# Cross-attention and FFN: split fp32r products, a scaled P, and the second half's queries and maxima moved ahead

## What was changed

The maximum pass becomes one fp32r matmul for a tile and a group, against keys laid out block-diagonally (kbd), with four banks in turn. Queries and keys are split into an fp32r part and an fp32r remainder, and the scores are the sum of three products of these. The FFN's operands V1, U2, the scaled P and H are split likewise; hidden units are taken in pairs of chunks, and each fp32 matmul of the hidden and the down step becomes three fp32r matmuls. V1 and U2 are split by ScalarE and GpSimd during attention, H by ScalarE (first half's upper part) and VectorE. The diagonal matrices go; a small matmul spreads rstd over the partitions and P is multiplied by it. On TensorE, the second half's queries and maxima stand ahead of the first half's products with V, and all products with V of the second half follow its scores and the first half's turn back. The projections, the products with V and ones, the turns, the first matmul of the FFN (U1) and its last (V2) keep fp32 operands.

```diff
             def max_pass(half, g):
                 n = G * half + g
-                pe.wait_ge(q_done, n + 1)
+                pe.wait_ge(q_hi, n + 1)
                 if n == 0:
-                    pe.wait_ge(kf_done, 1)
-                if g:
-                    pe.wait_ge(max_done, n)
-                elif half:
+                    pe.wait_ge(kbd_dve, 2)
+                    pe.wait_ge(kbd_act, 2)
+                if half == 1 and g == 0:
                     pe.wait_ge(exp_done, G)
                 for k in range(2):
-                    t = 2 * half + k
-                    for j in range(J):
-                        rows_j = slice(HD * j, HD * (j + 1))
-                        mm = pe.matmul(quad[:, j, N * k:N * (k + 1)], q[rows_j, g, P * t:P * (t + 1)], kf[rows_j, g, :],
-                                       start=True, stop=True)
-                mm.then_inc(max_full, 1)
+                    t, s = 2 * half + k, 2 * g + k
+                    if s >= 4:
+                        pe.wait_ge(max_done, 2 * G * half + s - 3)
+                    pe.matmul(max_bank[s % 4][:, 0:J * N], qh[:, g, tile_cols(t)], kbd[:, g, :],
+                              start=True, stop=True).then_inc(max_full, 1)
 
...
-            def scores(half, g):
-                n = G * half + g
-                if g:
-                    pe.wait_ge(exp_done, n)
-                else:
+            def scores(half, pair):
+                if half or pair:
+                    pe.wait_ge(exp_done, G * half + 2 * pair)
+                if pair == 0:
                     pe.wait_ge(mt_done, half + 1)
-                if n == 0:
+                    pe.wait_ge(q_lo, G * half + G)
+                if half == 0 and pair == 0:
                     pe.wait_ge(select_done, 1)
-                for j in range(J):
-                    rows_j = slice(HD * j, HD * (j + 1))
-                    pe.matmul(quad[0:N, j, 0:TH], kf[rows_j, g, :], q[rows_j, g, half_cols(half)], start=True, stop=False)
-                for j in range(J):
-                    rows_j = slice(HD * j, HD * (j + 1))
-                    mm = pe.matmul(quad[0:N, j, 0:TH], select[rows_j, g, :], mneg_t[rows_j, half_cols(half)],
-                                   start=False, stop=True)
+                    pe.wait_ge(kl_done, 1)
+                tokens = half_cols(half)
+                for i in range(2):
+                    g = 2 * pair + i
+                    at = slice(TH * i, TH * (i + 1))
+                    for j in range(J):
+                        r = slice(HD * j, HD * (j + 1))
+                        pe.matmul(quad[0:N, j, at], kbd[r, g, N * j:N * (j + 1)], qh[r, g, tokens], start=True, stop=False)
+                    for j in range(J):
+                        r = slice(HD * j, HD * (j + 1))
+                        pe.matmul(quad[0:N, j, at], kl[r, g, :], qh[r, g, tokens], start=False, stop=False)
+                    for j in range(J):
+                        r = slice(HD * j, HD * (j + 1))
+                        pe.matmul(quad[0:N, j, at], kbd[r, g, N * j:N * (j + 1)], ql[r, g, tokens], start=False, stop=False)
+                    for j in range(J):
+                        r = slice(HD * j, HD * (j + 1))
+                        mm = pe.matmul(quad[0:N, j, at], select[r, g, :], mneg_t[r, tokens], start=False, stop=True)
                 mm.then_inc(sc_full, 1)
...
+            def turn_back(t):
+                half, k = divmod(t, 2)
+                pe.wait_ge(x1_done, t + 1)
+                if t == 0:
+                    pe.wait_ge(rinv_done, 2)
+                for c in range(DC):
+                    mm = pe.transpose(back_bank[half][k][:, P * c:P * (c + 1)], x1[:, t, P * c:P * (c + 1)], ident[:])
+                mm.then_inc(back_full, 1)
...
+            def spread_rstd(half):
+                pe.wait_ge(ln2_rstd, half + 1)
+                for k in range(2):
+                    t = 2 * half + k
+                    mm = pe.matmul(rsb_bank[half][:, P * k:P * (k + 1)], rs2[:, t:t + 1].to_broadcast([P, P]), ident[:],
+                                   start=True, stop=True)
+                mm.then_inc(rsb_full, 1)
...
+            def hidden(half, pair):
+                n = FP * half + pair
+                if pair == 0:
+                    pe.wait_ge(mid_hi, half + 1)
                 if n == 0:
+                    pe.wait_ge(v1_lo, 4)
+                if n == 1:
+                    pe.wait_ge(q_lo, 2 * G)
+                if n == 2:
+                    pe.wait_ge(mid_done, 1)
                 if n >= RING:
+                    pe.wait_ge(gelu_done, 2 * (n + 1 - RING))
+                for i in range(2):
+                    cols = slice(P * (2 * pair + i), P * (2 * pair + i + 1))
+                    o = h_bank[n % RING][:, TH * i:TH * (i + 1)]
+                    pe.matmul(o, v1s[:, 0, cols], mid[:, 0, half_cols(half)], start=True, stop=False)
+                    pe.matmul(o, v1s[:, 1, cols], mid[:, 0, half_cols(half)], start=False, stop=False)
+                    if pair == 0:
+                        pe.wait_ge(mid_done, half + 1)
+                    mm = pe.matmul(o, v1s[:, 0, cols], mid[:, 1, half_cols(half)], start=False, stop=True)
+                mm.then_inc(h_full, 1)
+
+            def down2(half, pair):
+                n = FP * half + pair
+                if half == 0:
+                    pe.wait_ge(h_hi_act, pair + 1)
+                else:
+                    pe.wait_ge(h_hi_dve, pair + 1)
                 if n == 0:
+                    pe.wait_ge(u2_lo, 4)
+                o = u2_bank[half][:, 0:TH]
+                for i in range(2):
+                    f = 2 * pair + i
+                    for part in range(2):
+                        pe.matmul(o, u2s[:, part, f, :], hs[:, n % HOLD, 0, TH * i:TH * (i + 1)],
+                                  start=(f == 0 and part == 0), stop=False)
+                pe.wait_ge(h_lo, n + 1)
+                for i in range(2):
+                    f = 2 * pair + i
+                    mm = pe.matmul(o, u2s[:, 0, f, :], hs[:, n % HOLD, 1, TH * i:TH * (i + 1)],
+                                   start=False, stop=(f == FC - 1))
+                mm.then_inc(h_used, 1)
...
             scores(0, 0)
             project_q(1, 0)
             scores(0, 1)
+            mean_u1()
             project_q(1, 1)
-            scores(0, 2)
             project_q(1, 2)
-            scores(0, 3)
+            max_pass(1, 0)
+            max_pass(1, 1)
             project_q(1, 3)
-            mean_u1()
+            max_pass(1, 2)
             weights_values(0, 0)
+            max_pass(1, 3)
             weights_values(0, 1)
-            max_pass(1, 0)
             weights_values(0, 2)
-            max_pass(1, 1)
             weights_values(0, 3)
-            max_pass(1, 2)
-            max_pass(1, 3)
-            turn_y(0)
             turn_max(1)
             scores(1, 0)
+            turn_y(0)
             scores(1, 1)
-            weights_values(1, 0)
-            scores(1, 2)
-            weights_values(1, 1)
-            scores(1, 3)
             turn_back(0)
-            weights_values(1, 2)
+            turn_back(1)
             down1(0)
-            weights_values(1, 3)
+            spread_rstd(0)
+            for g in range(G):
+                weights_values(1, g)
+            hidden(0, 0)
+            hidden(0, 1)
+            hidden(0, 2)
             turn_y(1)
-            for f in range(RING):
-                hidden(0, f)
-            for f in range(FC):
-                down2(0, f)
-                if f == 7:
-                    turn_back(1)
-                if f == 10:
+            for pair in range(FP):
+                down2(0, pair)
+                if pair + RING < FP:
+                    hidden(0, pair + RING)
+                if pair == 3:
+                    turn_back(2)
+                if pair == 4:
+                    turn_back(3)
+                if pair == 5:
                     down1(1)
-                if f + RING < FC:
-                    hidden(0, f + RING)
-                else:
-                    hidden(1, f + RING - FC)
-            for f in range(FC):
-                down2(1, f)
-                if f == 3:
+                    spread_rstd(1)
+            for pair in range(RING):
+                hidden(1, pair)
+            for pair in range(FP):
+                down2(1, pair)
+                if pair == 1:
                     up2(0)
-                if f + RING < FC:
-                    hidden(1, f + RING)
-            up2(1)
+                    up2(1)
+                if pair + RING < FP:
+                    hidden(1, pair + RING)
+            up2(2)
+            up2(3)
...
+            def turned_back(t):
+                half, k = divmod(t, 2)
+                act.wait_ge(back_full, t + 1)
+                act.activation(x1t[:, :, tile_cols(t)], back_bank[half][k][:].rearrange("p (c t) -> p c t", c=DC),
```

(257 more changed lines are left out.)

268 lines of the change are left out of this document (118 added, 150 removed).

## The computation

```python
xn = layernorm(layernorm(x)) * norm_g + norm_b       # x: (2, 2048, 512)
cn = layernorm(ctx) * tnorm_g + tnorm_b              # ctx: (2, 77, 384)
q, k, v = xn @ Wq + bq, cn @ Wk + bk, cn @ Wv + bv   # 16 heads of 32
w = softmax(q @ k.T / sqrt(32))                      # for each head, over 77 keys
x = x + w @ v
P = layernorm(x) @ U1                                # 512 -> 128
H = gelu(P @ V1 + b1)                                # 128 -> 2048
x = x + (H @ U2) @ V2 + b2                           # 2048 -> 128 -> 512
```

## The kernel as it stood

| | |
|---|---|
| time, median of 3 runs (lowest to highest) | 122.26 us (122.17 to 122.5) |
| the profiled execution: time, span of its slowest core | 122.79 us, 121.0 us |
| spans of the eight cores | 111.8 to 121.0 us |
| busy: TensorE matmul, weight load | 104.4 us (86%), 76.6 us (63%) |
| busy: VectorE, ScalarE, GpSimd | 39.6, 37.7, 11.2 us |
| chain that ended last, by engine | PE 79%, DVE 8%, issue 4%, ACT 4%, DMA 2% |
| mean granted TensorE clock, slowest core | 0.854 |

### One profiled run, no edit

The page is one execution under the profiler, slowest core; times in us unless marked ns, Lnnn a source line. Parts: engine busy times, 40 slices in busy tenths (PEclk is TensorE's granted clock), DMA queues, the critical chain, the costliest instruction groups (busy, mean ns, idle before and its releaser), DMA issues.

```text
span 121.0 us, 2010 instructions; the slowest of 8 cores (111.8 to 121.0 us)
## 1 busy us (share of the span) xinstructions
PE 104.4 (86%) x705; PEld 76.6 (63%) x705; DVE 39.6 (33%) x86; ACT 37.7 (31%) x67; POOL 11.2 (9%) x26
## 2 busy tenths in 40 slices
PE   3979999399999969557599599979999999999970
PEld 3969977274477745346333395657898888688720
DVE  0744124654310023532965002159632101310032
ACT  4053111312165411100333650015616255255400
POOL 5240000110000000000054000000730000000000
PEclk9999999955999999955555555599998999999999
DMA  2899989910000000000000000000000000040004
GB/s 54 200 300 324 320 268 405 351 49 0 0 5 0 0 0 0 5 0 0 0 0 8 0 0 0 0 0 5 0 0 0 0 0 0 5 173 0 0 0 173
DMA packets 3352, 8.01 MB, mean 66 GB/s; under 512 B 502, under 2 KB 579, under 8 KB 3088
## 3 DMA queue, kind: packets, MB, share of 16 engines
q1 hardware_dynamic: 3344, 7.90, 20.0%
HBM read 6.85 MB, written 1.05 MB: 65 GB/s over the span
## 4 chain that ended last, share of the span: by engine, by line
PE 79%; DVE 8%; issue 4%; ACT 4%; DMA 2%; POOL 0%; DVEq 0%; ACTq 0%; POOLq 0%
PE quad L340 12%; PE bank L225 11%; PE quad L348 6%; PE bank L348 6%; PE quad L262 6%; PE quad L242 5%; PE bank L284 4%; PE bank L290 4%; PE bank L204 3%; PE quad L319 3%; PE quad L327 3%; DVE mneg L545 2%; PE bank L358 2%; PE bank L196 2%; PE bank L305 2%
## 5 line engine op out<-in xcount | busy, mean ns | idle before, releaser
L461 ACT ACTIVATE h<-quad,vec 128x256 f32<-128x256 f32 x32 | 15.0, 474 | 16.5 <-PE quad L340 16.5
L340 PE MATMUL quad<-mid,v 128*128 128x256 f32 x64 | 18.9, 383 | 0.0
L225 PE MATMUL bank<-xt,wq 128*128 128x256 f32 x64 | 15.6, 389 | 0.0
L454 ACT ACTIVATE w<-quad 77x1024 f32<-77x1024 f32 x8 | 8.2, 1020 | 20.7 <-PE quad L265 20.7
L340 PEld LDWEIGHTS quad<-mid,v 128*128 128x128 f32 x64 | 12.1, 192 | 2.0 <-issue 0.5
L225 PEld LDWEIGHTS bank<-xt,wq 128*128 128x128 f32 x64 | 11.6, 190 | 2.5 <-issue 1.1
L545 DVE TENSOR_REDUCE mneg<-quad 128x4 f32<-128x308 f32 x16 | 6.9, 475 | 11.9 <-PE quad L242 11.9
L348 PE MATMUL quad<-h,u 128*128 128x256 f32 x32 | 9.7, 386 | 0.0
L348 PE MATMUL bank<-h,u 128*128 128x256 f32 x32 | 9.3, 381 | 0.0
L262 PE MATMUL quad<-q,kf 32*77 32x256 f32 x64 | 7.3, 535 | 1.9 <-ACT w L454 1.3
L242 PEld LDWEIGHTS quad<-kf,q 32*128 32x128 f32 x128 | 5.2, 217 | 4.2 <-issue 4.2
(11 more groups left out here) (94 smaller groups left out, 118.8 us busy)
## 6 DMA issues: line engine op xcount, KB each, us to landing
xs<-in_x SPq DMA_DIRECT2D x4, 256.0 KB, 5.9
wq<-in_Wq SPq DMA_DIRECT2D x4, 256.0 KB, 6.9
v<-in_V SPq DMA_DIRECT2D x1, 1024.0 KB, 13.1
u<-in_U SPq DMA_DIRECT2D x1, 1024.0 KB, 15.1
out<-xs SPq DMA_DIRECT2D x4, 256.0 KB, 2.1
wk<-in_Wk SPq DMA_DIRECT2D x3, 256.0 KB, 5.4
wv<-in_Wv SPq DMA_DIRECT2D x1, 768.0 KB, 9.6
u<-in_U SPq DMA_DIRECT2D x1, 256.0 KB, 9.9
```

The source lines that it names most:

```text
L225: mm = pe.matmul(o[:, 0:TH], wq[:, g, P * c:P * (c + 1)], xt[:, c, half_cols(half)], start=(i == 0), stop=(i == DC - 1))
L340: pe.matmul(h_bank[n % RING][:, 0:TH], v1[:, P * f:P * (f + 1)], mid[:, half_cols(half)], start=True, stop=True).then_inc(h_full, 1)
L454: act.activation(w[:, half, J * g:J * (g + 1), :], quad[0:N, :, 0:TH], ACT.Exp).then_inc(exp_done, 1)
L461: act.activation(h[:, f, :], h_bank[n % RING][:, 0:TH], ACT.Gelu_apprx_tanh, bias=col["b1"][:, f:f + 1]).then_inc(gelu_done, 1)
```

## A guess before measuring

TensorE was taken to bound the kernel from 32 us on, a good third of that time at half clock. Gains of 5 + 8 + 8 = 21 us, with 2 us against, led to a forecast of 102 us, range 94 to 109.

## Measured

Run time went down by 8.5%.

The changed kernel takes 112.06 us (111.38 to 112.23) against 122.31 us before: ratio 0.9151, 95% interval 0.911 to 0.9192, a gain of 10.2 us where 20 were forecast.

| | before | after |
|---|---|---|
| first scores of the first half | 32.0 | 30.5 |
| first scores of the second half | 57.24 | 48.71 |
| first hidden matmul of the FFN | 81.42 | 65.72 |
| last down matmul ends | 115.2 | 103.4 |
| span | 121.0 | 110.5 |

What follows compares the result with a forecast made beforehand.

Steps and rivals of the forecast that it cites:

- counted as a gain of 5 us: FFN hidden and down steps: three fp32r passes per fp32 matmul give back 6.4 us on 64 matmuls, counted as 5 us.
- 8 us for the earlier maxima: Attention: with the maxima earlier, the second half's scores start some 8 us earlier, shorter maximum passes and scores included.
- 8 for the stage after: Second half's attention, 57.2 to 81.4 us: half the waits for exponentials and a shorter chain, entered as 8 us.
- the spread between 6 and 10 us: Stage from 57.2 to 81.4 us: gain of 6 to 10 us, depending on the clock that it gets.
- if the splitting of H keeps up: FFN: condition on the 6.4 us; ScalarE's gelu and rounding for a pair set against 1.3 us of TensorE.
- The single price: FFN: an fp32r pass of 256 columns about 0.11 us, three 0.33, against 0.43 for one fp32 matmul.
- The start: Start of the kernel: 2 us lost to added VectorE and ScalarE work.
- The way to slower: FFN waits at each pair for gelu, rounding and subtraction, clock at half: some 55 us, total about 124; chance 0.05 slower.

## Afterwards

### Why the prediction was right in direction and wrong in size

The kernel gained 10.2 us where 20 were forecast mainly because the FFN, counted as a gain of 5 us, lost 3.9: TensorE waited there for the splitting of H, and with that left out the kernel took 105.4 us instead of 112.06. The gain itself came from attention.

**Main cause of the gain.** The kernel before lost some 6 to 9 us on seven of its eight cores to TensorE's low clock, 1.2 GHz, in the second half's attention, and the changed kernel has 0.90 there where it had 0.56 (from the second half's first scores to the FFN, slowest cores). Before, TensorE waited for VectorE's reductions of the second half's maxima, and for the copy of the sums and the turned maxima that stand behind them (us in total, times, longest):

```profile
PE bank L298 <- DVE sums L555: 1.5, 1, 1.5
PE quad L242 <- DVE mneg L545: 1.1, 1, 1.1
PE quad L262 <- DVE mneg_t L551: 0.7, 1, 0.7
```

It was busy 8.7 us of the 12 from 45 to 57 us; the clock fell (0.76 in that stretch), and in the 16 us that followed it was 0.50 on the slowest core. Two single edits to the old fp32 kernel show what this costs. With only the order on TensorE changed (maxima ahead of the products with V, the turn of the outputs behind the first scores) the kernel took 113.9 us. With the old order and 13 useless matmuls in the waits it took 114.4 us, although the second half's scores began as late as before (56.96 against 57.24 us): that is the clock alone, 7.9 us. The whole change took 112.06 us, the old kernel 122.3. By the first hidden matmul the changed kernel is 15.7 us ahead, so the clock is about half of what attention and the start gained; that it is worth as much with the shorter passes of the changed kernel no run shows.

The page of before held this in two numbers that I did not put together: spans of 111.8 to 121.0 us for eight cores that do the same work. The 111.8 us belong to core 1, with a mean clock of 0.950, the 121.0 us to core 7 with 0.854. Core 1 fell to the low clock as well (0.72 from 45 to 57 us), but was back at 1.00 in the stretch from 57 us, where core 7 had 0.50, and began the FFN 8.8 us before it. The Trainium skill tells of such a case: "TensorE: Matmul & The Clock Gate", section "HAM oscillation — how this bites in real kernels", has a kernel whose waits between bursts of matmuls put the array back to its low clock, and the cure there is a loop with fewer waits. The traces here agree: the stretch from 57 to 73 us had 0.50 with the waits and 1.00 with them filled, 7.9 us in the total. In that kernel the wait was for DMA, here for VectorE.

**Attention: right in sum, in part by luck.** I forecast 8 us for the earlier maxima and 8 for the stage after, 16 us together. From the first half's first scores to the first hidden matmul 49.4 us became 35.2, a gain of 14.2: 7.0 up to the second half's scores, 7.2 after them. My reasons were partly others: I gave the clock only the spread between 6 and 10 us, and named earlier starts, shorter passes and a shorter chain as the source. The fp32r passes and what goes with them in attention do bring something on top: with the FFN put back to fp32 the changed kernel took 107.4 us, 6.5 us less than the old kernel with the order alone (113.9). How these divide among the clock (0.90 against 0.83 in the second half's attention, slowest cores), shorter passes, the scaled P in place of the diagonal matrices and the later products with V wasn't separated.

**The FFN: the step that failed.** I counted 5 us of gain, "if the splitting of H keeps up", after setting ScalarE's work for a pair of chunks against TensorE's; VectorE's subtraction got no price there. The splitting did not keep up: the FFN went from 33.8 to 37.7 us. With the FFN's matmuls back in fp32 the changed kernel took 107.4 us instead of 112.06, and the FFN 34.2 us; some 1.4 us of that difference are the clock at the FFN's start, by the one core of the changed kernel that kept 1.00 throughout (36.3 us). With all matmuls kept and only the splitting of H left out (its remainder zero) it took 105.4 us, and the FFN 31.6 us at the changed kernel's clock: the matmuls alone would have gained, and the splitting took 6.7 us of the time, 6.1 of them in the FFN. The term of the sum was +5 and should have been -3.9. The other terms, in the profiled executions: the start -2 forecast and +1.5 measured, attention +16 and +14.2, and 1.3 us lost between the last down matmul and the end, which had no term and whose cause stays open. So the 19 us of my terms (103 us by the sum, where I put 102) became 10.5, and the 8.9 us of the FFN are the main part.

**What I did wrong in that step** was to compare sums of busy time. For a pair of chunks ScalarE has 0.84 us of gelu and 0.64 of rounding, about as much as TensorE's 1.44 us, and VectorE 0.69 of subtraction; from 65.7 to 103.5 us both are busy barely more than half of the time (21.1 and 19.4 of 37.8 us). But their programs are fixed, and other work of the second half's attention stands between the pairs. VectorE has a division and a residual, 0.69 us each, between two subtractions, so pairs come every 2.0 us (down matmuls on the subtraction's result at 72.98, 74.98) where TensorE needs 12 passes of 0.12 us, 1.44. Later it stands at the multiplication of the second half's P, whose copy comes at 84.4 us, while the rounded H of a pair lies ready from 83.2 us: the subtraction starts at 86.26 us, and TensorE waits 1.8 us for it:

```profile
82.56 0.63 ACT L539 ACTIVATE hs<-wv 128x512 fp32r<-128x512 f32 x1
...
84.99 0.42 DVE L683 TENSOR_TENSOR wk<-quad,wk 128x256 f32<-128x256 f32 x1 [3.00 <-ACT wk L513]
...
87.09 0.47 PE L391 MATMUL bank<-hs,u2s 128*128 128x256 f32 x2 [1.83 <-DVE hs L698]
```

L539 is the rounding of H, L683 the multiplication of P, L391 the last products of the down step. The order is read from the trace; no run changed it alone. In the kernel before H went from ScalarE straight to TensorE, and a half's 16 chunks all had buffers; TensorE waited for nothing from the first hidden to the last down matmul.

**The single price** was a little off too: 0.11 us for an fp32r pass of 256 columns by estimate, 0.12 measured, 0.36 for three against 0.43 for fp32. That makes 4.5 us for 64 matmuls, not 6.4. The page "FP8 and Floating Point Precision" of the Trainium skill, section "TensorE Precision Notes", says that true fp32 takes four passes through the array. An estimate by that rule, with an fp32r pass taken as one of the four, is three quarters of an fp32 matmul, 0.32 us of 0.43; the trace is a little above it with 0.36.

**The start** was to cost 2 us and gained 1.5 (first scores at 30.5 us instead of 32.0). **The way to slower** that I had named, a chain of gelu, rounding and subtraction with the clock at half, came half true: the chain was there, but the clock, 0.60 in the FFN's first 4.3 us, stayed at 1.00 from 70 us on.

### What to carry to other kernels

When cores that do the same work differ in span and in granted clock, read the stretch before the clock falls: a wait of TensorE there may cost more afterwards than in itself, and a few useless matmuls in it show in one run how much. Replacing one fp32 matmul of 256 columns by three fp32r products saved only 16% of TensorE's time here (0.36 us in place of 0.43), so the splitting must stand in no queue behind other work; check the order of each engine's program between one use and the next, not the sum of its busy times.

### What the runs showed of the hardware

One fp32r pass of 128x256 with a weight load of its own takes 0.12 us at full clock, 0.21 at half; at full clock the weight load's 0.19 us, longer than the pass, is hidden. VectorE rounds 128x512 from fp32 to fp32r in 0.42 us, and subtracts two such tiles in 0.69; ScalarE needs 0.63 us for the rounding. After the same waits the clock came back on one core and not on the others: in the kernel before, the stretch from 57 to 73 us had 1.00 on core 1 and 0.50 to 0.53 on the other seven, by the same program. Why it came back on core 1 stays open. From 45 us to that stretch no recorded wait of TensorE was longer than 1.5 us.
